# Second cross-attention: TensorE's program written out for 32 batches in place of a loop over pairs

## The edit

`batches` gets an argument `written`. Where it is set, all 35 turns (-2 to 32) are emitted as straight code, with constants for the batch, its parity and its half, and there is no loop. Only TensorE's call in `attn1_phase` sets it; the other engines keep their loops, and the lists of steps stay as they are.

```diff
--- before.py
+++ after.py
@@ -455,7 +455,7 @@
     return steps + [(kind, n) for kind, n, off in pe if kind in "MX" and off == -1]
 
 
-def batches(eng, steps, attend, work):
+def batches(eng, steps, attend, work, written=False):
 
 
     def turn(batch):
@@ -465,6 +465,10 @@
             if exists(at, B):
                 (work if makes else attend)(kind, n, at)
 
+    if written:
+        for b in range(-2, B + 1):
+            turn((b, b % 2, b // 2))
+        return
     for b in range(-2, 3):
         turn((b, b % 2, b // 2))
     with eng.Fori(0, (B - 6) // 2) as i:
@@ -2229,7 +2233,7 @@
                     if third == 2:
                         last.then_inc(s["values_done"], 1)
 
-            batches(pe, order["tensor"], attend, work)
+            batches(pe, order["tensor"], attend, work, written=True)
 
 
 def final_phase(nc, g, io):
```

## The program it belongs to

```
x = x + L0_xattn(layernorm(x), ctx, mask)     # 16 heads of 128, 4 key/value heads, RMS norm of q and k
x = x + L0_ffn(layernorm(x))                  # 32 experts, top 6, and a shared one
x = x + L1_xattn(layernorm(x), ctx)           # the stage of the change
x = x + L1_ffn(layernorm(x))                  # quantised 256 -> 1024 -> 256

def L1_xattn(x, cond):                        # 16 heads of 16
    q = qdq(x) @ qdq(wq).T + bq
    k, v = split(cond @ wkv.T + bkv)
    attn = softmax(q k^T / sqrt(16))          # over 1500 keys, for each of 32 batches
    return qdq(attn v) @ qdq(wp).T + bp
```

## The kernel as it stood

| | |
|---|---|
| time, median of 3 runs | 4555.95 us (4551.31 to 4557.84) |
| the profiled execution | 4552.26 us, span 4550.2 us |
| TensorE busy over the span | 3858.7 us, 85% |
| TensorE's mean granted clock | 0.918 |
| turns 3 to 28 of the second attention (the loop) | 3372.96 to 4256.54 us |
| second attention, first scores to last | 3277.6 to 4344.8 us |

### One profiled run, no edit

One profiled execution on the slowest core, in us unless ns is written; L12 is line 12 of the kernel. 1 busy time (PEld: TensorE's weight loads), 2 busy tenths in 40 slices (PEclk: granted clock), 3 DMA queues, 4 the chain that ended last, 5 costly groups with the idle time before them and its releaser, 6 DMA issues. The chain is left out here.

```text
span 4550.2 us, 104541 instructions
## 1 busy us (share of the span) xinstructions
PE 3858.7 (85%) x34578; PEld 2964.3 (65%) x34579; DVE 3453.0 (76%) x5403; ACT 2420.2 (53%) x4087; POOL 2747.2 (60%) x2145
## 2 busy tenths in 40 slices
PE   5659999999999999999997746871499999999945
PEld 3427777777777777777776635761276766766734
DVE  4658888888888887888884364437798888888957
ACT  4625555555555554555553043331187777777833
POOL 5567777777777776777770173337355555555532
PEclk8879999999999999999998868995699999999956
DMA  6258778868878787788764486554354444444410
GB/s 248 106 124 164 162 169 178 166 143 179 166 154 175 167 160 163 163 167 174 175 144 130 132 240 158 140 130 126 116 127 122 125 119 125 125 120 123 115 33 25
DMA packets 1236100, 657.47 MB, mean 144 GB/s; under 512 B 1087825, under 2 KB 1162449, under 8 KB 1230654
## 3 DMA queue, kind: packets, MB, share of 16 engines
q1 hardware_dynamic: 1218654, 606.60, 58.1%
q0 software_dynamic: 9216, 22.03, 1.6%
q10 hardware_dynamic: 7760, 22.55, 1.4%
HBM read 187.16 MB, written 142.34 MB: 72 GB/s over the span
## 5 line engine op out<-in xcount | busy, mean ns | idle before, releaser
L2007 POOL TENSOR_TENSOR b_pTl<-b_pe,b_pTh 125x1344 f16<-125x1344 f32 x192 | 538.3, 2804 | 484.0 <-ACT b_pTh L2066 460.3
L111 PE MATMUL a_pa<-a_pTh,a_ch 125*128 125x224 f16 x3072 | 798.8, 260 | 24.8 <-issue 13.0
L113 PE MATMUL a_pa<-a_pTh,a_cl 125*128 125x224 f16 x3072 | 798.2, 260 | 0.0
L112 PE MATMUL a_pa<-a_pTl,a_ch 125*128 125x224 f16 x3072 | 797.8, 260 | 0.0
L698 ACT ACTIVATE a_pr<-a_pr,a_nmax 112x1500 f32<-112x1500 f32 x256 | 395.1, 1543 | 561.7 <-DVE a_nmax L777 561.7
L826 POOL TENSOR_TENSOR a_ksq<-a_kb 125x512 f32<-125x512 f32 x384 | 435.6, 1134 | 280.0 <-DVE a_kb L759 204.6
L843 POOL TENSOR_TENSOR a_kb<-a_kb,a_rk 125x512 f32<-125x512 f32 x384 | 511.0, 1331 | 68.5 <-POOL a_kb L843 34.3
L777 DVE CUSTOM_DVE_ANT_0 a_pr<-a_ps,a_mask 112x1500 f32<-112x1500 f32 x256 | 439.6, 1717 | 127.5 <-PE a_ps L113 127.3
L791 DVE SCALAR_TENSOR_TENSOR a_pl<-a_pr,a_inv,a_ph 112x1500 f16<-112x1500 f32 x256 | 508.4, 1986 | 12.5 <-ACT a_ph L705 11.7
L2112 DVE TENSOR_REDUCE b_mx<-b_ps 112x3 f32<-112x1500 f32 x256 | 439.2, 1716 | 97.4 <-PE b_ps L2189 96.0
L2059 ACT ACTIVATE b_pe<-b_pt 125x448 f32<-125x448 f32 x768 | 393.3, 541 | 164.5 <-PE b_pt L2211 159.1
(11 more groups left out here) (376 smaller groups left out, 10884.8 us busy)
## 6 DMA issues: line engine op xcount, KB each, us to landing
b_ks<-b_kn SPq DMA_DIRECT2D x768, 93.8 KB, 2.2
scratch_cT<-a_cT SPq DMA_DIRECT2D x64, 768.0 KB, 4.5
b_cT<-scratch_cT SPq DMA_DIRECT2D x32, 1536.0 KB
a_ctx<-ctx SPq DMA_DIRECT2D x128, 360.0 KB
scratch_xd<-q_zero ACTq DMA_DIRECT2D x4, 4736.0 KB
scratch_yd<-e_y SPq DMA_DIRECT2D x74, 256.0 KB, 2.2
scratch_oT<-a_ot SPq DMA_DIRECT2D x16, 896.0 KB, 4.4
m_oT<-scratch_oT SPq DMA_DIRECT2D x16, 896.0 KB
```

What stands on the lines that cost most here:

```text
L111: nc.tensor.matmul(out, a_hi, b_hi, start=start, stop=False)
L112: nc.tensor.matmul(out, a_hi, b_lo, start=False, stop=False)
L113: return nc.tensor.matmul(out, a_lo, b_hi, start=False, stop=stop)
L2007: nc.gpsimd.tensor_tensor(pTl[:, n % 2, :, 0:RP], pe_[:, n % NP], pTh[:, n % 2, :, 0:RP], ALU.subtract).then_inc(s["l_pool"], 1)
```

## A guess before measuring

TensorE's matmul stream was taken to bound the second attention. Jump pauses (32.3 us) and clock dips (21.2 us) sum to 53.5 us, taken as 55 us with 1.2 us of short waits and register work: forecast 4500 us, range 4492 to 4513.

## Timing with the edit

Run time went down by 1.1%.

The median went from 4554.21 us (4551.31 to 4557.84, 4 runs) to 4502.77 us (4498.96 to 4508.30, 4 runs). The ratio is 0.989, 95% interval 0.9877 to 0.9902. The forecast was 4500 us in a range of 4492 to 4513. The profiled execution spans 4501.1 us, 49.1 us less than before.

What follows compares the result with a forecast made beforehand.

Steps and rivals of the forecast that it cites:

- The bound and its place: Second attention: TensorE's own stream of matmuls is the bound, with VectorE some 2 us a turn behind.
- Term 1: TensorE's 12 jumps back in the second attention: their idle pieces, mean 2.69 us, vanish; gain 32.3 us.
- Term 2: TensorE's clock falls after each of the 12 pauses, 1.77 us more busy time each; gain 21.2 us.
- The check by clean turns: 26 second-attention turns at 31.88 us, as turn 28, against 883.58 us: 54.7 us gained, 51.8 to 57.8 by other clean turns.
- the waste per jump: TensorE's instruction fetches: one or two blocks fetched ahead are thrown away at each of the 12 jumps.
- The covers: Second attention: other engines' jumps and SyncE's DMAs, possibly hidden by TensorE's pause, cost nothing without it; VectorE has 0.4 us in hand.
- the paragraph on instruction memory: TensorE's loop body isn't kept: only two 16 KB blocks are held, so code is fetched anew each time round.
- the third rival: The pause ahead of a turn comes from DMA or a bank, not the branch, and stays: 4556 us; chance 0.04.
- The first rival: Another engine, VectorE, shows through in the second attention, costing 10 us: 4511 us; chance 0.07.
- The clock rival: TensorE's clock dips come from something other than the pause and stay: 4522 us; chance 0.04.
- the rival that the pause isn't the branch's: TensorE's pause is a wait for queries, keys or a free bank and stays: 4556 us; chance 0.04.
- the fetch rival: Fetching straight code can't keep up with TensorE: 96 blocks stalling 2.69 us each cost 258 us, 4759 us; chance 0.03.

Runs made afterwards that it cites:

- hint_back_edge: Kernel before the change, TensorE's loop in the second attention kept but its jump back announced by one instruction: 4495.90 us, ratio 0.9884 to before.
- pause_12b: Written-out kernel plus 12 pauses of TensorE (28 unused semaphore increments each) where the loop had jumped: 4554.78 us, ratio 0.9996 to the kernel before.
- pause_24b: Written-out kernel plus 24 shorter pauses of TensorE (20 unused semaphore increments each) ahead of turns 4 to 27: 4544.86 us, ratio 0.9980 to the kernel before.
- written_all: Written-out kernel with VectorE, ScalarE and GpSimd also written out in the second attention: 4494.30 us, ratio 0.9867 to the kernel before.
- four_turns: Kernel before with TensorE's second-attention loop at four turns an iteration, 5 jumps back in place of 12: 4515.43 us, ratio 0.9918 to before.
- pause_12: Written-out kernel plus 12 pauses of TensorE (63 unused semaphore increments each) ahead of turns 5, 7, ... 27: 4633.12 us, ratio 1.0176 to the kernel before.
- pause_24: Written-out kernel plus 24 pauses of TensorE (41 unused semaphore increments each) ahead of turns 4 to 27: 4670.23 us, ratio 1.0264 to the kernel before.

## Looking back

### Why the prediction was right, point by point

The bound and its place held. TensorE's stream set the time of a turn before, and sets it after: busy 825.40 of 829.51 us.

Term 1 (32.3 us) held. The "issue" pieces are gone, and hint_back_edge and pause_12b show from both sides what they were: with the fetch taken away the stage is as short as without a branch, and with a pause of nearly the same size in its place the time is that of before.

Term 2 (21.2 us) held, and it was the term that no view of waits shows. Busy time over the stage fell by 846.53 - 825.40 = 21.1 us. pause_12b brings it back without a jump, and pause_24b shows that short pauses don't.

The check by clean turns (54.7 us, 51.8 to 57.8) met 54.07 us. Of its 1.2 us beyond the two terms, for short waits and register work, 0.6 came. I had taken turn 28 as typical, 31.88 us; the mean turned out 829.51 / 26 = 31.90. The prediction of the stage, 826 to 832 us, held; so did the fetches, 298 down to between 274 and 286, nearly: they were 271, 27 fewer. (The 96 fetches for the 26 turns were 88.) The term that was mis-sized was the waste per jump, put at one or two blocks; it was 27 / 12 = 2.25.

The covers. VectorE's 0.37 us in hand at a turn's start was still there in turn 5 of the changed kernel, right behind its own jump, and SyncE's waits in turns 28 to 30 are 25.5 us there: no engine came to the fore. The short idle pieces went down by 0.6 us instead of up.

The forecast of the total was 2.8 us too low. The profiled spans differ by 49.1 us where the stage gives 54.07; the other 5 us lie outside it. Turn 3 starts 2.0 us later (3374.99 against 3372.96 us), and from the start of turn 31 to the end the two traces have these windows, before and then after:

```profile
4320.29:4550.20 229.91, 110.39 (x1070) 89.88 (x1068) 158.68 (x362) 83.24 (x218) 76.10 (x83) 0.62 0.11 30
```

```profile
4268.24:4501.10 232.86, 111.36 (x1070) 91.50 (x1068) 158.67 (x362) 83.24 (x218) 75.99 (x83) 0.61 0.11 30
```

That is 2.95 us. Neither looks like the change's work: hint_back_edge, with the same stage to 0.01 us, had turn 3 start at 3365.54 us, 9.5 us earlier than after, and in pause_12b it was 3374.71. Stages that the change doesn't touch vary by several microseconds between executions, as the medians' spread says. That code of the last stage moved to other addresses, for which I had allowed one or two microseconds, can neither be shown nor excluded by these runs.

Where the working failed: the paragraph on instruction memory. I concluded from 298 fetches that code is fetched anew each time round, which is so, and from there that TensorE holds only two blocks of 16 KB. hint_back_edge refutes the second: 108 fetches vanish, and a body of some 7 blocks stays. Of the two sentences in the Trainium skill, "Runtime: NRT & Kernel Launch", section "Instruction fetch mechanics", the first (room for 2048 instructions) is the one that this run bears out, with a body of 1718 matmuls and weight loads that stays. The forecast was not touched, because the price of the jump came from its own rows. A body that stays, by which I had the third rival's time, was real, but only once the jump was announced. The same skill's figure of about 108 ns for a compare-and-branch ("Advanced Engine Details and Errata", section "Control Flow Timing") is nearer once the target is at hand: 228 ns here, and 88 for the branch not taken.

The first rival was small but not nil: the other engines' loops cost 3.3 us in the stage (written_all), spread over the turns and not at the jumps. The clock rival is refuted by pause_12b and by the mean of 1.00 in the changed kernel, the rival that the pause isn't the branch's by hint_back_edge; the fetch rival by the changed kernel itself, whose 26 turns of straight code have no "issue" idle.

### What to carry to other kernels

A loop whose body is long can cost more on the engine that bounds than its branch shows: look for idle pieces released by nothing, count them against the iterations, and compare the busy time of the same work behind a pause and elsewhere, since the clock's part is in no list of waits. If the bound engine jumps, write the loop out or announce the jump; the two were worth the same here, and the announcement needs one line and no more code. Then look at the other engines' jumps, too: nearly harmless in the second attention (their loops cost 3.3 us), about as dear as TensorE's own in the first (14 us against 13).

### What the runs showed of the hardware that was not expected

- An announced jump of TensorE takes 0.23 us in place of 3.75 (a plain one in the short loops of line 97 0.21 us), and its fetches fall by 9 per jump: some 7 blocks, 1718 matmuls and weight loads with the loop's register work stay held. In the first attention's six-turn loop the announcement took the branch from 4555 to 377 ns, but the fetches stayed.
- Behind none of the 24 pauses of TensorE of 1.5 to 1.8 us (pause_24b) did the clock fall to its lower level (1.2 GHz); behind the 1.92 us in turn 0 it fell in the kernel before and not in written_all. Of the longer ones some did and some didn't: in four_turns 2.25 and 2.79 us passed, 2.51, 2.73 and 3.13 us did not, and in pause_12b one of 2.78 us passed and the other 11 (2.75 to 2.95) did not. In the loop before, all 12, of 2.3 to 3.2 us, were followed by a dip.
- An increment of a semaphore by TensorE's sequencer takes 0.16 us when many follow each other, by the difference of pause_12 and pause_24.
- Announcing the jumps of the other engines in the first attention gave 14 us in all, where their branches are listed with 40 to 68 ns: the price of a jump may stand in no row of the branch itself.
